# Three steps of the mix without a scan, the last scan behind it, skip and z gate moved off VectorE

## The chip, the cores and the metric

One core of a Trainium2 chip runs the whole program in one launch. It has TensorE (matmuls and transposes, writes PSUM), VectorE, ScalarE and GpSimd (element by element), and SyncE, which issues most transfers. The metric is the device time of one execution. Three executions took 1715.37, 1715.57 and 1720.08 us, median 1715.57.

In the profile PE is TensorE, PEld its weight load, DVE VectorE, ACT ScalarE, POOL GpSimd, SP SyncE.

## The reference

Eight sequences of 1024 tokens with 128 features go through four layers, each followed by a residual sum and a layer norm. Cut to what matters here:

```python
x = layernorm(x + attn0(x))      # A: layer norm, unit rows, scores with 512 keys, (1 - arccos(s)/pi)^9, times q_weight
x = layernorm(x + ffn0(x))       # B: router, top 2 of 8 experts, all experts computed: sum_e gate_e * relu(x W1_e + b1_e) W2_e
x = layernorm(x + ssm(x))        # C: below
x = layernorm(x + switch_ffn(x)) # D: top 1 of 8 experts with a capacity of 128 tokens, gelu, back to the tokens

# C: xs and z are halves of x @ W_in; xs goes through a causal convolution of 4 taps and silu
dt = softplus(xs @ W_dt + b_dt)          # 256 channels x 1024 tokens
Bs = xs @ W_x                            # 16 states x 1024 tokens
h[n] = h[n] * exp(-A[n] * dt) + Bs[n]    # for each of 16 states, one scan along the tokens
y  = (sum_n h[n] + D * xs) * silu(z)     # "skip" is D * xs, "z gate" the product
out = y @ W_out
```

## The kernel before, in words

Channels lie on the 128 partitions, tokens along the free axis. C's 256 channels are two halves (d = 0, 1), so a sequence needs 32 scans of 128x1024, k = 0 to 31, the first 16 of them for d = 0. Scan k (line 1008) reads its decay exp(-A dt), made by ScalarE (line 707) into one of four buffers, and Bs, which TensorE spreads over the partitions into two PSUM banks (line 1329); it writes one of eight buffers of the tile `wide`. GpSimd adds each result onto the tile YX (line 575; the profile calls the tile XS, of which YX is a view). Only at k = 0 and 16 VectorE does it, with the skip in the same instruction (line 1021). Behind the last add of a half VectorE multiplies YX by the z gate (line 995). An instruction of one element, the "clear" (line 1025), stands behind the other scans: it releases GpSimd's add.

A **stage** works on several sequences at once. Its longest part, the **mix**, has 32 steps: for sequence b it computes layer B (line 1299 "up", ReLU on ScalarE, line 749, gate product on VectorE, line 1083, line 1320 "down"), and beside it the scans of sequence b-1, the first layer norm of A for sequence b+1 and the output sum and norm of D for sequence b-3 (`d_out`, from step 0 on). In step j of the mix scan j+2 stands ahead of the gate product; so steps 0 to 29 have a scan, and the last two have none. Two scans (`LEAD`) stand ahead of the mix, in the part called **lead** here: the delta products (line 1480), the Bs product (line 1486), its split into three bf16 parts (lines 1221 to 1230), the router's logits and gates (line 1175, then 937 to 955 and 1189 to 1195), and two scans. Behind the mix follow the four score products of A (line 1363), their clips (line 1134), the output product of C (line 1415), and the remaining layers.

Order is written out by hand: `schedule` calls `part(name, ...)` in one order, and each engine's block picks its instructions of that part; semaphores that count up tie the engines. Sequences 0 to 5 have all of this beside their scans, sequence 6 has no layer A beside it, and sequence 7's scans stand alone, with half of the adds done by TensorE. Where D's output sum is in the mix (`d_out`), the sum reads two SBUF tiles (line 1039).

## Time and profile before

| | |
|---|---|
| median of three executions | 1715.57 us |
| profiled execution, and its span | 1719.74 us, 1718.0 us |
| busy: VectorE, TensorE, ScalarE, GpSimd | 79%, 74%, 58%, 42% of the span |
| chain that ended last | TensorE 35%, "issue" 30%, VectorE 24%, ScalarE 8%, GpSimd 2% |
| scans | 584.2 us in 256 |
| GpSimd's adds | 451.1 us in 226, 276.4 us idle ahead of them |
| granted TensorE clock, mean | 0.87 of 2.4 GHz |

The shares are averages over stages with different limits. "Issue" is time in which an engine waited for nothing that the profile shows. The span is what lies between the first and the last instruction; the execution is 1.7 us longer. Every time below is of this one execution, and it is 4.2 us above the median.

### The profile page before, as it was taken

Reading aid. Unit: us, or ns where it says so; the run is one execution under the profiler, and the core shown is the slowest. Engines: PE = TensorE matmul, PEld = TensorE weight load, DVE = VectorE, ACT = ScalarE, POOL = GpSimd, SP = SyncE. Lnnn points to the kernel's source line nnn. Section 1 sums busy time; section 2 is a strip of 40 time slices with the busy share of each in tenths; the row PEclk is TensorE's granted clock in tenths of the full one; section 3 lists DMA queues with packets and bytes.
Section 4 is the critical chain, followed back from the end, with each engine's and each line's share of the span. In section 5 each row is a group of like instructions: output and inputs, shape, how many; then the busy total and the mean of one; then the engine's idle time right before and its main releaser. Section 6 shows DMA issues by size and latency. Waiting matters only on the chain.

```text
span 1718.0 us, 15989 instructions
## 1 busy us (share of the span) xinstructions
PE 1271.4 (74%) x5036; PEld 654.5 (38%) x5036; DVE 1358.0 (79%) x2442; ACT 1000.4 (58%) x1344; POOL 725.4 (42%) x446
## 2 busy tenths in 40 slices
PE   2289578857888788796788788877779687766533
PEld 1234332334225622472236322562237223551233
DVE  2543889997998799888989899879988898329821
ACT  3524766575667657675658666765767563455302
POOL 2001036714682466426651658146642664343311
PEclk9679879987999889998999789988999798787756
DMA  7000000001000100010000100010000000110001
GB/s 205 13 0 1 0 13 1 0 1 37 0 1 1 44 6 25 1 37 12 25 1 13 36 25 1 1 44 6 25 0 26 12 25 1 41 32 13 12 24 37
DMA packets 53333, 34.12 MB, mean 20 GB/s; under 512 B 7145, under 2 KB 50072, under 8 KB 53248
## 3 DMA queue, kind: packets, MB, share of 16 engines
q1 hardware_dynamic: 49152, 25.05, 5.2%
q0 software_dynamic: 4096, 8.05, 1.6%
q8 instruction: 40, 0.66, 0.2%
q14 instruction: 45, 0.37, 0.1%
HBM read 20.32 MB, written 13.11 MB: 19 GB/s over the span
## 4 chain that ended last, share of the span: by engine, by line
PE 35%; issue 30%; DVE 24%; ACT 8%; POOL 2%; DMA 1%; DVEq 0%; SPq 0%; POOLq 0%; ACTq 0%
PE PS L1299 6%; PE PS L1320 5%; PE PS L1480 4%; DVE wide L1008 4%; DVE hidden L1083 4%; PE PS L1433 3%; DVE bst L918 3%; PE PS L1363 3%; PE PS L1465 2%; DVE wide L1139 2%; PE PS L1538 2%; PE PS L1290 2%; DVE XS L1021 2%; PE PS L1486 2%; PE PS L1525 2%
## 5 line engine op out<-in xcount | busy, mean ns | idle before, releaser
L1008 DVE TENSOR_TENSOR_SCAN wide<-wide,PS 128x1024 f32<-128x1024 f32 x256 | 584.2, 2282 | 13.3 <-ACT wide L707 11.8
L575 POOL TENSOR_TENSOR XS<-XS,wide 128x1024 f32<-128x1024 f32 x226 | 451.1, 1996 | 276.4 <-DVE clear_of L1025 271.5
L1299 PE MATMUL PS<-XT,w1b_s 128*128 128x512 f32 x512 | 311.3, 693 | 0.0
L707 ACT ACTIVATE wide<-DT,nega 128x1024 f32<-128x1024 f32 x256 | 290.6, 1139 | 31.6 <-DVE wide L1008 28.0
L749 ACT ACTIVATE hidden<-PS,b_s 128x512 f32<-128x512 f32 x256 | 174.5, 683 | 200.9 <-DVE hidden L1083 156.9
L1320 PE MATMUL PS<-hidden,w2b_s 128*128 128x512 f32 x512 | 274.5, 619 | 4.8 <-DVE hidden L1083 4.8
L1083 DVE TENSOR_TENSOR hidden<-hidden,PS 128x512 f32<-128x512 f32 x256 | 168.9, 666 | 45.9 <-PE PS L1307 43.6
L1320 PEld LDWEIGHTS PS<-hidden,w2b_s 128*128 128x128 f32 x512 | 97.4, 195 | 129.8 <-issue 114.8
L1329 PE MATMUL PS<-bs3T,sel_bs 48*128 48x512 bf16 x512 | 107.0, 420 | 49.7 <-DVE wide L1008 47.1
L1307 PE MATMUL PS<-g3T,sel_gate 24*128 24x512 bf16 x128 | 51.1, 399 | 95.5 <-DVE hidden L1083 88.8
L611 POOL TENSOR_TENSOR DT<-DT,hidden 128x1024 f32<-128x1024 f32 x16 | 37.6, 2348 | 181.8 <-DVE X L930 140.0
L1299 PEld LDWEIGHTS PS<-XT,w1b_s 128*128 128x128 f32 x512 | 84.4, 203 | 71.7 <-issue 65.8
L1329 PEld LDWEIGHTS PS<-bs3T,sel_bs 48*128 48x128 bf16 x512 | 24.3, 94 | 193.4 <-DVE wide L1008 134.8
L1465 PE MATMUL PS<-XT,win_s 128*128 128x512 f32 x128 | 72.3, 720 | 31.3 <-DVE XS L1204 21.5
L1433 PE MATMUL PS<-qw,wide 128*128 128x128 f32 x512 | 65.5, 290 | 36.8 <-DVE wide L1150 36.8
L1307 PEld LDWEIGHTS PS<-g3T,sel_gate 24*128 24x128 bf16 x128 | 11.7, 91 | 195.4 <-DVE hidden L1083 164.5
L638 POOL TENSOR_TENSOR held_p<-bias_bc 128x1 f32<-128x1 f32 x8 | 1.5, 192 | 191.4 <-DMA slot_y<-Y 191.4
L631 POOL DMA_INDIRECT slot_x<-X,put_i x64 | 70.1, 1095 | 20.1 <-issue 19.8
L1433 PEld LDWEIGHTS PS<-qw,wide 128*128 128x128 f32 x512 | 63.2, 205 | 38.9 <-DVE wide L1150 38.9
L1480 PE MATMUL PS<-XA,wdt_s 128*128 128x512 f32 x128 | 72.5, 719 | 0.0
L1538 PE MATMUL PS<-w2d_s,hidden 128*128 128x128 f32 x512 | 68.5, 280 | 5.3 <-ACT ZS L733 3.9
L1525 PE MATMUL PS<-XT,w1d_s 128*128 128x128 f32 x512 | 70.0, 285 | 1.4 <-ACT XT L869 1.4
(194 smaller groups left out, 2117.6 us busy)
## 6 DMA issues: line engine op xcount, KB each, us to landing
...
```

The lines of the kernel that those rows point to most:

```text
L575: g.tensor_tensor(out=YX[:, d, :], in0=YX[:, d, :], in1=HS[:, k % N_H, :], op=ALU.add)\
L707: s.activation(dA[:, k % N_A, :], DT[:, d, :], ACT.Exp, scale=nega[:, d, n_:n_ + 1])\
L749: s.activation(HR[:, j % 2, :], PS[:, Z0 + j % 2, :], ACT.Relu, bias=b1_s[:, e, f:f + 1]).then_inc(sems["relu_done"], 1)
L1008: v.tensor_tensor_scan(HS[:, k % N_H, :], dA[:, k % N_A, :], flat(PS[:, bank:bank + 2, :]), 0.0, ALU.mult, ALU.add)\
L1083: v.tensor_tensor(out=HG[:, j % 3, :], in0=HR[:, j % 2, :], in1=PS[:, GATE, :], op=ALU.mult).then_inc(sems["hg_done"], 1)
L1299: m.matmul(PS[:, Z0 + j % 2, :], w1b_s[:, e, f * P:(f + 1) * P], XT1[:, h * CH:(h + 1) * CH], start=True, stop=True).then_inc(sems["z_ps_d ...
L1320: m.matmul(PS[:, ACC, :], w2b_s[:, e, f, :], HG[:, j % 3, :], start=False, stop=(j % (E * NFB) == E * NFB - 1)).then_inc(sems["oB_acc_done ...
L1329: ins = m.matmul(PS[:, SPR + 2 * (k % 2) + h, :], sel_bs[rows, k % NS:k % NS + 1].to_broadcast([3 * NS, P]), bs3T[rows, :], start=True, st ...
L1433: ins = m.matmul(PS[:, 2 + h, r * P:(r + 1) * P], L1[:, h, i, r * P:(r + 1) * P], qw[:, i, :], start=(i == 0), stop=(i == NI - 1))
L1465: m.matmul(PS[:, in_bank(k), :], win_s[:, d * P:(d + 1) * P], XT2[:, h * CH:(h + 1) * CH], start=True, stop=True)\
L1480: ins = m.matmul(PS[:, 4 + NC_ * d + h, :], wdt_s[:, i, d * P:(d + 1) * P], XA[:, i, h * CH:(h + 1) * CH], start=(i == 0), stop=(i == ND - 1))
L1525: ins = m.matmul(PS[:, e % 2, f * P:(f + 1) * P], w1d_s[:, e, f * P:(f + 1) * P], XDT[:, e * P:(e + 1) * P], start=True, stop=True)
```

## The change

Eight edits, all in the order of work and in who does it:

1. `scans_beside` and `HOLDS`: steps 5, 7 and 9 of the mix hold no scan. Scan k stands in a later step, up to three; steps 10 to 31 hold scans 9 to 30, and scan 31 (`BEHIND`) stands behind the mix.
2. The skip is no longer fused with scans 0 and 16. ScalarE writes D * xs into YX ahead of the mix (`c_skip`), and GpSimd adds all 32 results.
3. The z gate is GpSimd's, behind the last add of each half (`Z_AT`: behind the adds of k = 23 and 31). Only sequence 7 keeps it on VectorE.
4. `d_out` starts at step 4 where one sequence has it: its sum in steps 5 and 7, four instructions each, its statistics in step 9; its norm on ScalarE from step 18.
5. The transposes of A's queries stand behind the mix, in banks 0 and 1, in halves, and not ahead of its last two down products; score products and down products are in another order, and the first scores read the first half alone.
6. In the lead both delta products run ahead of the Bs product, which waits for the ReLUs that free its bank.
7. GpSimd's first delta add waits for the split of Bs (`bs3_done`), the second for the gates (`g3_done`); the eight scatters of a sequence stand together between them.
8. Scan 0 stands ahead of the routing.

```diff
-        SCORES = (4, 6, 0, 4)
+        SCORES = (4, 0, 6, 4)
-        LEAD, EXTRA = 2, 0
+        LEAD, HOLDS = 2, (5, 7, 9)
+        Z_AT = (NS + NS // 2 - 1, NK - 1)
...
         def scans_beside(j):
-            before_j, after_j = (LEAD + n + min(n // 2, EXTRA) for n in (j, j + 1))
-            return range(before_j, after_j)
+            first_k = LEAD + j - sum(h < j for h in HOLDS)
+            return range(first_k, first_k if j in HOLDS else min(first_k + 1, NK))
+
+        BEHIND = range(LEAD + NJ - len(HOLDS), NK)
+        def d_at(d, n):
+            return 4 if len(d) == 1 else 10 * n
...
                 if has_c1:
-                    part("c_delta", c1, 0, a if has_a else None)
-                    part("c_bs", c1, 0)
+                    part("c_delta", c1, 0)
...
                     part("c_delta", c1, 1)
+                    part("c_bs", c1, 0)
...
+                if has_c1:
+                    part("scan_ahead", c1, range(0, LEAD // 2))
                 if has_d and not inline:
-                    part("d_scatter", i, 0)
+                    part("d_scatter", i)
                 if has_a:
                     part("b_route", a, 0)
                 if has_c1:
-                    part("scan_ahead", c1, range(0, LEAD // 2))
+                    part("c_skip", c1)
                     part("c_soft", c1, 1, a if has_a else None)
-                if has_d and not inline:
-                    part("d_scatter", i, 1)
...
             def add_state(c, k, shared=False):
...
+                for d in range(ND):
+                    if not shared and k == Z_AT[d]:
+                        pool.wait_ge(sems["y_sum_done"], raised("y_sum_done", c, NS * (d + 1)))
+                        g.tensor_tensor(out=YX[:, d, :], in0=YX[:, d, :], in1=ZS[:, d, :], op=ALU.mult)\
+                            .then_inc(sems["yz_done"], 1)
...
-                    if a is not None and d == 0:
-                        pool.wait_ge(sems["x1_done"], raised("x1_done", a, 1))
+                    if d == 0:
+                        pool.wait_ge(sems["bs3_done"], raised("bs3_done", b, 1))
                     elif a is not None:
-                        pool.wait_ge(sems["vB"], raised("vB", a, 12))
+                        pool.wait_ge(sems["g3_done"], raised("g3_done", a, 1))
...
+                elif what == "c_skip":
+                    act.wait_ge(sems["xa_done"], raised("xa_done", b, ND))
+                    for d in range(ND):
+                        s.activation(YX[:, d, :], XA[:, d, :], ACT.Copy, scale=dsk[:, d:d + 1])\
+                            .then_inc(sems["skip_done"], 1)
+                    decay(b, 2)
...
                 d = k // NS
-                if k % NS == 0:
-                    v.scalar_tensor_tensor(out=YX[:, d, :], in0=XA[:, d, :], scalar=dsk[:, d:d + 1],
-                                           in1=HS[:, k % N_H, :], op0=ALU.mult, op1=ALU.add)\
-                        .then_inc(sems["clear_done"], 1)
-                else:
-                    v.memset(clear_of[:, :], 0.0).then_inc(sems["clear_done"], 1)
+                v.memset(clear_of[:, :], 0.0).then_inc(sems["clear_done"], 1)
...
+                    if h == 0 and b >= 2:
+                        act.wait_ge(sems["y_sum_done"], raised("y_sum_done", b - 2, NK))
```

**The lead on VectorE.** The first stretch is before, the second after: from the norm that gives x1 to the router's first reduction, in the lead of a sequence. `bsr` and `bs` are the split of Bs, `lg` the logits, `wide<-wide,PS` is a scan.

```order
L930 TENSOR_SCALAR X<-XL,mv,rstd 128x128 x8
L1227 CAST bs<-bsr 128x8x16
L1228 TENSOR_TENSOR bsr<-bsr,bs 128x128
L1230 CAST bs<-bsr 128x8x16
L1175 TENSOR_TENSOR lg<-PS,br_bc 128x64
L937 TENSOR_REDUCE m<-lg 128x8
```

```order
L955 TENSOR_SCALAR X<-XL,mv,rstd 128x128 x8
L1245 COPY bsr<-PS 128x128
L1247 CAST bs<-bsr 128x8x16
L1248 TENSOR_TENSOR bsr<-bsr,bs 128x128
L1251 CAST bs<-bsr 128x8x16
L1252 TENSOR_TENSOR bsr<-bsr,bs 128x128
L1254 CAST bs<-bsr 128x8x16
L1034 SCALAR_TENSOR_TENSOR wide<-wide,PS 128x1024
L1045 MEMSET clear_of 128x1
L1199 TENSOR_TENSOR lg<-PS,br_bc 128x64
L962 TENSOR_REDUCE m<-lg 128x8
```

All six instructions of the split now stand behind the norm, and scan 0 with a clear stands ahead of the logits; before, scan 0 and the skip stood behind the last `oh` of the routing.

**Steps 4 to 7 of a mix on VectorE.** `hidden<-hidden,PS` is the gate product of a step, `Y<-XD,gk,X` the sum of D. Before (steps 0 to 2, where it stood) and after:

```order
L1083 TENSOR_TENSOR hidden<-hidden,PS 128x512
L1039 SCALAR_TENSOR_TENSOR Y<-XD,gk,X 128x128 x2
L1025 MEMSET clear_of 128x1
L1008 SCALAR_TENSOR_TENSOR wide<-wide,PS 128x1024
L1083 TENSOR_TENSOR hidden<-hidden,PS 128x512
L1039 SCALAR_TENSOR_TENSOR Y<-XD,gk,X 128x128 x2
```

```order
L1034 SCALAR_TENSOR_TENSOR wide<-wide,PS 128x1024
L1104 TENSOR_TENSOR hidden<-hidden,PS 128x512
L1045 MEMSET clear_of 128x1
L1104 TENSOR_TENSOR hidden<-hidden,PS 128x512
L1059 SCALAR_TENSOR_TENSOR Y<-XD,gk,X 128x128 x4
L1034 SCALAR_TENSOR_TENSOR wide<-wide,PS 128x1024
```

Before, the clear stood behind the sum of its step. Now the clear of step 4 is ahead of step 5's product and sum, and no scan is between.

**The end of the mix on TensorE.** `hidden,w2b_s` is a down product, `g3T,sel_gate` a gate, `bs3T,sel_bs` a spread for a scan, `ident,XL` the transposes of the queries, `XT,knT` a pair of scores, `ident,SQ` the turn back of layer B. Before and after, from the last gate on:

```order
L1307 MATMUL PS<-g3T,sel_gate 128x512
L1283 MATMUL PS<-ident,XL 128x128 x8
L1320 MATMUL PS<-hidden,w2b_s 128x512
L1363 MATMUL PS<-XT,knT 128x512 x2
L1320 MATMUL PS<-hidden,w2b_s 128x512
L1363 MATMUL PS<-XT,knT 128x512 x2
L1320 MATMUL PS<-hidden,w2b_s 128x512
L1423 MATMUL PS<-ident,SQ 128x128 x8
```

```order
L1331 MATMUL PS<-g3T,sel_gate 128x512
L1353 MATMUL PS<-bs3T,sel_bs 128x512 x2
L1344 MATMUL PS<-hidden,w2b_s 128x512
L1353 MATMUL PS<-bs3T,sel_bs 128x512 x2
L1426 MATMUL PS<-ident,XL 128x128 x4
L1344 MATMUL PS<-hidden,w2b_s 128x512
L1426 MATMUL PS<-ident,XL 128x128 x4
L1391 MATMUL PS<-XT,knT 128x512 x2
L1344 MATMUL PS<-hidden,w2b_s 128x512
L1391 MATMUL PS<-XT,knT 128x512 x2
L1458 MATMUL PS<-ident,SQ 128x128 x8
```

Two spreads have come in; the transposes are split around a down product, and one down product fewer stands between the second scores and the turn back.

## Rows read from the trace of the kernel before

**Rows 1.** Groups of instructions: form, count | busy us, mean ns | idle us before.
```profile
L1008 DVE TENSOR_TENSOR_SCAN wide<-wide,PS 128x1024 f32<-128x1024 f32 x256 | 584.2, 2282 | 13.3 <-ACT wide L707 11.8 <-PE PS L1329 0.5 <-issue 0.4
...
L707 ACT ACTIVATE wide<-DT,nega 128x1024 f32<-128x1024 f32 x256 | 290.6, 1139 | 31.6 <-DVE wide L1008 28.0 <-POOL DT L611 3.6
...
L760 ACT ACTIVATE Y<-X 128x1024 f32<-128x1024 f32 x8 | 8.3, 1044 | 0.0
```

**Rows 2.** Stretches: length, busy PE, PEld, DVE, ACT, POOL (count); clock, DMA.
```profile
607.40:702.80 95.40, 82.21 (x208) 27.11 (x207) 94.59 (x142) 61.84 (x94) 64.37 (x32) 0.92 0.04 12
1351.40:1442.40 91.00, 80.37 (x201) 26.35 (x201) 90.25 (x122) 54.24 (x71) 57.55 (x29) 0.93 0.04 12
```

**Rows 3.** Timeline in mid-mix: start us, us, engine line op.
```profile
669.97 8.41 POOL L575 TENSOR_TENSOR XS<-XS,wide 128x1024 f32<-128x1024 f32 x4
...
674.60 0.66 DVE L1083 TENSOR_TENSOR hidden<-hidden,PS 128x512 f32<-128x512 f32 x1
...
677.39 2.07 DVE L995 TENSOR_TENSOR XS<-XS,ZS 128x1024 f32<-128x1024 f32 x1
```

**Rows 4.** Timeline, end of the same mix and first scores.
```profile
701.49 1.28 DVE L1083 TENSOR_TENSOR hidden<-hidden,PS 128x512 f32<-128x512 f32 x2 [0.47 <-PE PS L1307]
...
703.14 1.23 DVE L995 TENSOR_TENSOR XS<-XS,ZS 128x1024 f32<-128x1024 f32 x1 [0.36 <-POOL XS L575]
...
705.24 1.23 DVE L1134 TENSOR_SCALAR wide<-PS 128x1024 f32<-128x1024 f32 x1 [0.87 <-PE PS L1363]
...
709.81 3.60 PE L1363 MATMUL PS<-XT,knT 128*128 128x512 f32 x8
...
711.73 1.23 DVE L1134 TENSOR_SCALAR wide<-PS 128x1024 f32<-128x1024 f32 x1 [1.03 <-PE PS L1363]
```

**Rows 5.** Timeline of the lead ahead of this mix.
```profile
581.37 5.38 PE L1480 MATMUL PS<-XA,wdt_s 128*128 128x512 f32 x8
...
584.69 2.35 POOL L611 TENSOR_TENSOR DT<-DT,hidden 128x1024 f32<-128x1024 f32 x1 [3.44 <-DVE X L930]
...
590.04 0.98 POOL L631 DMA_INDIRECT slot_x<-X,put_i  x1 [0.30 <-issue]
...
591.06 0.22 DVE L1175 TENSOR_TENSOR lg<-PS,br_bc 128x64 f32<-128x64 f32 x1 [3.60 <-PE PS L1290]
...
594.65 2.29 DVE L1008 TENSOR_TENSOR_SCAN wide<-wide,PS 128x1024 f32<-128x1024 f32 x1 [0.46 <-ACT wide L707]
...
596.97 3.20 DVE L1021 SCALAR_TENSOR_TENSOR XS<-XA,dsk,wide 128x1024 f32<-128x1024 f32 x1
599.23 1.80 POOL L631 DMA_INDIRECT slot_x<-X,put_i  x1
...
603.97 1.01 ACT L830 ACTIVATE g3T<-PS 24x1024 bf16<-24x1024 bf16 x1 [5.29 <-PE PS L1445]
...
607.36 0.66 DVE L1083 TENSOR_TENSOR hidden<-hidden,PS 128x512 f32<-128x512 f32 x1
```

**Rows 6.** Clock by stretch, this lead and the next: columns as in Rows 2.
```profile
578.00:581.50 3.50, 3.50 (x34) 3.50 (x33) 3.40 (x22) 3.34 (x5) 2.64 (x3) 1.00 0.34 95
581.50:586.70 5.20, 5.20 (x11) 2.13 (x11) 5.01 (x13) 1.92 (x5) 2.01 (x1) 0.67 0.30 88
586.70:588.00 1.30, 1.30 (x17) 1.10 (x15) 0.72 (x2) 1.22 (x3) 1.15 (x3) 1.00 0.00 0
766.90:773.50 6.60, 6.60 (x10) 2.78 (x11) 5.72 (x14) 1.66 (x5) 3.08 (x3) 0.55 0.17 51
```

**Rows 7.** Timeline behind sequence 6's mix.
```profile
1445.05 3.74 PE L1415 MATMUL PS<-wout_s,XS 128*128 128x128 f32 x32
...
1450.97 1.28 DVE L1111 TENSOR_TENSOR Y<-PS,Y 128x512 f32<-128x512 f32 x2
```

**Rows 8.** Two lines of VectorE: count, shortest/median/longest ns, first and last start.
```profile
L1228 DVE TENSOR_TENSOR bsr<-bsr,bs x8: 293/2415/2418, 223.6 to 1527.9; 128x128 f32<-128x128 f32 x8
...
L1021 DVE SCALAR_TENSOR_TENSOR XS<-XA,dsk,wide x16: 1265/2060/3196, 235.6 to 1584.7; 128x1024 f32<-128x1024 f32 x16
```

171 lines of the change are left out of this document (93 added, 78 removed).

## The prediction

> **What bounds the kernel now.** I read the grouped instructions first, then the busy time by stretch, then the timeline of one mix, of its end and of the stage ahead of it. All seven mixes that carry scans are bound by VectorE: in the one from 607.40 to 702.80 it is busy 94.59 of 95.40 us, ScalarE 61.84, GpSimd 64.37, TensorE 82.21 at a mean clock of 0.92; the last one lasts 91.0 [rows 2]. The largest group is the scan, 256 of 2.28 us [rows 1]. One step is a scan and a gate product: from the product at 674.60 to the next VectorE instruction at 677.39 it takes 2.79 us, of which the product fills 0.58, the scan 2.21 [rows 3]. So what leaves VectorE in a mix shortens the kernel, until another engine is late. Behind the mix VectorE waits for TensorE's scores (0.87 and 1.03 us idle ahead of two clips) [rows 4]. In the stage ahead of the mix, the lead, the chain runs over TensorE's delta product (5.38 us), the router's logits at 591.06, then VectorE alone: routing, scan 0, skip, routing, scans 1 and 2, first gate product at 607.36 [rows 5].
>
> **Part 1, the lead (7 leads, sequences 0 to 6).** Before: the delta product ends at 581.37 + 5.38 = 586.75, the first gate product starts at 607.36, 20.6 us later [rows 5]. After, I count from W, the end of the Bs product, which is now last. VectorE's six splitting instructions come: the fifth takes 2415 ns in seven leads, beside GpSimd's first delta add, and 293 ns in the one where it stands alone [rows 8]. That add now comes behind them, so the six take at most 0.29 each: W+1.7. The first delta add now waits for them, 2.35 us: W+4.05. Decay 0, 1.14 [rows 1]: W+5.2. Scan 0, 2.28 [rows 1]: W+7.5; the logits are there before, at about W+4.3, as they were behind the delta product (591.06 - 586.75). First half of the routing, from 591.06 to 0.46 ahead of 594.65, 3.1: W+10.6. The skip (3.20 us at 596.97) is gone from VectorE; the second half of the routing takes what lies between its end and the two scans ahead of the gate product, 607.36 - 4.6 - 600.1 = 2.7: W+13.3. Scans 1 and 2, 2.3 each: the gate product at W+17.9. Gain 20.6 - 17.9 = 2.7.
> ScalarE gets two copies with a scale, 1024 wide, for which a plain copy of that size shows 1.04 [rows 1]. They lie between the exponential of the routing and the gate's transpose, where ScalarE last waited 5.29 us (603.97 [rows 5]), so they cost nothing; without that cover, 2.1.
> GpSimd issues eight scatters in one piece, 0.98 + 0.30 us each: from W+4.3 to W+14.6; the second delta add behind them, 2.35, ends at W+16.9, ScalarE's first ReLU, half as wide as the copy, some 0.6 later: W+17.5. So this new wait, with all of ScalarE's decays and ReLUs queued behind it, is just covered (0.4 us to spare). One scatter of 1.80 stands at 599.23 [rows 5]; half a microsecond more on the eight is already paid by the start of the mix.
> W itself moves. In before the clock is 1.00 during the Bs product, 0.67 in the second delta product behind it, 1.00 again in the transposes that follow [rows 6]; the second delta product thus takes 5.38, and 6.6 at a clock of 0.55 in two of the leads [rows 6], where the same eight instructions at full clock take 3.60. Now both delta products run ahead of the Bs product, so 1.8 us go (3.0 in two leads). The drop can come back in the x1 transposes and the logits, most of which scan 0 hides; I take 0.5 off. Bounds for this term: 0 and 3.0, and 2.1 lost if it all comes back (below). Leads: 5 x (2.7 + 1.8 - 0.5) + 2 x (2.7 + 3.0 - 0.5) = 20.0 + 10.4 = 30.4 us.
>
> **Part 2, the mix.** Gone from VectorE: one scan, 2.2 (it stands behind the mix now); the skip of k = 16, 1.2 (the shortest of the skips is 1265 ns [rows 8], a clear of 0.06 takes its place); the first z gate, 2.0 (2.07 us at 677.39 [rows 3]; 1.2 in sequence 6); the idle ahead of the last two products, 0.47 [rows 4], since scans now stand there: 5.9 us. Against it: steps 5, 7 and 9 have no scan, so there VectorE waits for TensorE. TensorE has 82.21 / 32 = 2.6 us of work a step. In sequences 0 and 1 steps 5 to 10 give VectorE 3 x 2.79 + 3 x 0.58 and some 2 us of statistics, 12.1, and TensorE 6 x 2.6 less three spreads, near 14: I take 1.5 us off. In sequences 2 to 6 the holds carry the output sum of the sequence two back: four two-input instructions in step 5, four in step 7, all normalisation statistics in step 9. Before, these stood ahead of the clear that releases GpSimd's add, so the two never met. Now the clear of step 4 comes first, the add (8.41 / 4 = 2.1 us, 669.97 [rows 3]) starts, and the sums come 0.6 us later. What that does is seen at the first z gate: 2.07 us beside an add that ends at 678.38, 1.23 with GpSimd idle at 703.14 [rows 3, 4]; also at the skip, 3.20 beside an add [rows 5] against 1.27 [rows 8]. So the sum waits until the add is done: 2.0 - 0.6 = 1.4 us, twice, 2.8. Bounds: 0 (the instructions slip in) and 4.0 (a second add slips in between). I take 2.8, plus 0.5 for steps 9 and 10.
> The Trainium skill's page "SBUF — State Buffer", section "Who interferes with whom", says that a VectorE instruction with two SBUF inputs and a GpSimd instruction that reads SBUF lock each other out for their whole length, and descriptor writing does not take the read side. By this rule the sums are held in full and the routing beside the eight scatters is not; without the rule the sum would be 14 us better. The rows on the z gate agree.
> Sequences 0, 1: 5.9 - 1.5 = 4.4 each. Sequences 2 to 5: 5.9 - 3.3 = 2.6 each. Sequence 6: 5.1 - 3.3 = 1.8. GpSimd gets 32 adds and 2 gates for 29 adds: 34 x 2.1 + 3 x 2.35 = 78.5 us of about 92, hidden. Its two affine steps come three steps later: 2.1 + 2.35 + 2.1 + 2.35 = 8.9 us behind scan 18, where ScalarE's square and the ReLU behind it are due four steps, 11.1 us, behind it and take 1.7: in time by half a microsecond.
>
> **Part 3, behind the mix.** Let T be the end of the gate product of step 30. The last product ends at T+2.85, the last scan at T+5.1. Eight score passes take 3.60 us (709.81 [rows 4]), so a product of two passes takes 0.9 and a pair of scores 1.8. TensorE turns the first half before T+0.5, the second by T+2.0; scores 0 wait for scan 30 (T+2.25), end T+4.1; the last down product, T+5; scores 1, T+6.8; the turn back, T+7.8; scores 2 from T+7.8, two microseconds to the clip: T+9.8. That is 6.95 behind the last gate product; before it is 711.73 - (701.49 + 1.28) = 8.96 [rows 4]. Gain 2.0 for each of six sequences, 12. The scan lies beside work of TensorE, so does the gate on GpSimd: add to T+7.2, gate to T+9.3, output product at T+11.6 only. The logarithms wait for the last add (T+7.2) and for the second clip (T+8.2): the clip decides, by one microsecond.
> In sequence 6 there are no scores in between. The output product, at 1445.05 before, 2.6 us behind the last gate product, now waits for scan, add and gate: 2.85 + 2.2 + 2.1 + 2.1 - 2.85 = 6.4 behind it, ends at 10.1, where VectorE came for it at 8.6 (1450.97) [rows 7]. Loss 1.8: sequence 6 gives 0 in all.
>
> **Part 4, the rest.** Sequence 7 has no mix beside its scans: skips 1.3 + 1.3, 2.6. The mix without scans: scores 0 stand behind one more product, -0.5.
>
> **The sum.** 30.4 + 2 x 4.4 + 4 x 2.6 + 0 + 12 + 2.6 - 0.5 = 63.7 us. The profiled execution took 1719.74 us (span 1718.0); minus 63.7 it is 1656.0. The median of the runs is 4.2 us lower: 1652.
>
> **The rivals.**
> A, the sums are not held: 5 x 2.8 = 14 us more gain, 1638. For it: each is an eighth of the z gate. Against: the z gate at 2.07 beside an add. Chance 0.15.
> B, the low clock comes back behind the Bs product, on transposes and logits. Some 3 of the 4.3 us up to the logits are TensorE's; at 1.2 GHz, the lower level, they double: W+7.2, the spread at W+7.8, and scan 0 starts there and not at W+5.2: 2.6 a lead, 2.1 more than I took off, x 7 = 15: 1667. For it: the drop follows the Bs product each time. Against: the clock is 1.00 in the transposes at 586.70 [rows 6]. The Trainium skill's page "TensorE: Matmul & The Clock Gate", section "PE-mode transpose", says that transposes do not count as activity that releases the clock; by it B is what happens, and what the change gives in W it takes back. Chance 0.17.
> C, the scatters take 1.80 + 0.30 each where they now lie together: the second delta add ends at W+23.5, the mix starts 6.2 later, six leads, 37 us: 1689. One of the eight takes 1.80 now, beside VectorE's skip, which is gone. Chance 0.05.
> D, TensorE swallows the gain in the mixes (its 82.21 us at clock 0.92 become over 90 if the clock is lower there): the 19 us of part 2 go, 1671. Chance 0.09.
> E, slower: GpSimd becomes the bound of the mix. Its place is the chain of adds onto one tile, with 34 instead of 29 links, which scans (eight later), the square of the next sequence and the logarithms wait for. It decides from (92.8 - 7.05) / 34 = 2.5 us a link, eats all gain at 2.8, and at 2.9 gives some 1725. For it: other GpSimd instructions of the size take 2.35. Against: this form takes 2.1, and GpSimd is idle a third of each mix. Chance 0.04.
> My forecast has 0.50, with its own range 1640 to 1666.
>
> **How the numbers follow.** Low end: A and no drop at all (14 + 3.5): 1634. High end: B with C at half (15 + 17): 1684; outside stay E, full C and a few mixtures. What a measurement can tell from no change is 0.3%, 5 us: faster is all but E and a C that meets D: 0.94; within 0.3% 0.02; slower 0.04.
>
> **What would show it.** In the profile after: mixes 2.6 us shorter for sequences 2 to 5 and 4.4 for 0 and 1, no instruction of GpSimd's chain over 2.4 us; the sums of steps 5 and 7 starting only where an add ends (A: right behind the product); 18 us from the Bs product to the first gate product; the second delta product at 3.6; the second clip pair 7 us behind the last product. I am wrong if ScalarE idles ahead of the first ReLU for over a microsecond, if VectorE idles for TensorE in mid-mix, or if the output product of sequences 0 to 5 waits for the gate.

## The result and the profile after

The changed kernel takes 1665.82 us (median of four executions, 1660.09 to 1668.04) where the kernel before, with one execution more than shown above, takes 1717.82: 0.9691 of before, 95% interval 0.966 to 0.9723. A second timing on another occasion gave 0.9669 (0.9645 to 0.9693). Forecast were 1652 us and a gain of 63.7; gained were 52 by the medians and 51.7 by the two profiled executions (1719.74 and 1668.04 us). The time lies in the stated range, 14 us above the predicted one and at the upper edge of the range given for the likeliest case (1640 to 1666). It is nearer to the 1667 of rival B.

From the page of the changed kernel, the scans as in [rows 1], and GpSimd's adds (form and count, then busy us, mean ns, idle us before):

```profile
L1034 DVE TENSOR_TENSOR_SCAN wide<-wide,PS 128x1024 f32<-128x1024 f32 x256 | 583.8, 2280 | 46.6 <-PE PS L1353 39.0
L587 POOL TENSOR_TENSOR XS<-XS,wide 128x1024 f32<-128x1024 f32 x242 | 483.1, 1996 | 229.8 <-DVE clear_of L1045 222.2
```

The scans themselves cost what they did. What is new is behind the bar: they waited 13.3 us before, and now 46.6, of which 39.0 for TensorE's spread. Nearly all of that is the first scan of the seven leads, 5.1 to 5.3 us each. It is the wait to look into.

To find where the gain is, I cut both profiles at the same marks in every sequence: the first delta pass, the first gate product and the last gate product. Sums over the sequences, in us:

| stretch | forecast | measured gain |
|---|---|---|
| leads (first delta pass to first gate product), 7 | 30.4 | 22.5 (2.5 to 2.8, 4.5 in two) |
| mixes (first to last gate product), 7 | 21.0 | 20.4 (5.3, 4.8, 1.4, 2.7, 2.7, 2.7, 0.7) |
| behind the mix, sequences 0 to 5 | 12.0 | 11.9 (0.1, 1.4, 3.8, 2.2, 2.1, 2.2) |
| behind the mix, sequence 6 | -1.8 | -3.7 |
| sequence 7 | 2.6 | 0.8 |
| first mix and what precedes it | -0.5 | -0.2 |

So the mixes and what stands behind them came out by the forecast in sum; the lead gave three quarters, and the two ends fell short.

The lead of sequence 4 in the changed kernel, from its timeline (start us, us, engine, line, operation; in brackets the idle time ahead and what ended it):

```profile
919.27 3.64 PE L1519 MATMUL PS<-wx_s,XA 128*128 128x16 f32 x32
...
924.76 2.35 POOL L629 TENSOR_TENSOR DT<-DT,hidden 128x1024 f32<-128x1024 f32 x1 [5.52 <-DVE bs L1254]
...
925.77 3.58 PE L1314 MATMUL PS<-wr_s,XT 128*128 128x8 f32 x16
927.14 2.19 ACT L724 ACTIVATE wide<-DT,nega 128x1024 f32<-128x1024 f32 x2
...
929.29 1.04 PE L1353 MATMUL PS<-bs3T,sel_bs 48*128 48x512 bf16 x4
930.01 2.29 DVE L1034 TENSOR_TENSOR_SCAN wide<-wide,PS 128x1024 f32<-128x1024 f32 x1 [5.33 <-PE PS L1353]
...
932.34 0.22 DVE L1199 TENSOR_TENSOR lg<-PS,br_bc 128x64 f32<-128x64 f32 x1
...
934.75 2.17 ACT L883 ACTIVATE XS<-XA,dsk 128x1024 f32<-128x1024 f32 x2
...
938.11 2.34 POOL L629 TENSOR_TENSOR DT<-DT,hidden 128x1024 f32<-128x1024 f32 x1 [0.68 <-DVE g L980]
...
942.54 0.66 DVE L1104 TENSOR_TENSOR hidden<-hidden,PS 128x512 f32<-128x512 f32 x1
```

W is 922.91, the end of the Bs product. The decay of scan 0 is done at about 928.3, but the scan starts at 930.01, W+7.1, because its spread stands in TensorE's queue behind the sixteen logit matmuls of 925.77, which take 3.58 us. The clock in this stretch (length, busy PE, PEld, DVE, ACT, POOL with counts; clock, DMA share, GB/s):

```profile
912.40:919.27 6.87, 6.87 (x18) 3.05 (x17) 5.73 (x27) 5.74 (x10) 5.31 (x6) 1.00 0.27 69
919.27:922.91 3.64, 3.64 (x35) 3.64 (x34) 2.31 (x11) 3.03 (x8) 0.00 (x0) 1.00 0.47 139
922.91:925.00 2.09, 1.19 (x12) 0.89 (x11) 1.56 (x6) 1.13 (x2) 0.24 (x1) 0.67 0.00 0
925.00:927.00 2.00, 2.00 (x14) 1.82 (x12) 0.00 (x0) 1.11 (x2) 2.00 (x1) 0.50 0.00 0
927.00:930.00 3.00, 3.00 (x16) 2.39 (x15) 0.00 (x0) 2.93 (x4) 2.29 (x4) 0.50 0.08 25
```

Compare [rows 6]: before, the stretch at 0.67 was the second delta product, and the transposes behind it ran at 1.00. Now both delta products have 1.00, and the low level, 0.50 of 2.4 GHz, lies on the turns (the transposes of x1 and Bs) and the logits.

### The profile page after: what moved, and what is told of

It reads as the page before. It is cut to its first block, busy times and chain, and to the rows that moved or that the text cites. A ratio compares the mean times of both kernels' runs of the same rounds, so it can differ in the third digit from the quotient of the medians.

```text
span 1666.3 us, 16085 instructions
## 1 busy us (share of the span) xinstructions
PE 1277.2 (77%) x5036; PEld 668.3 (40%) x5036; DVE 1303.2 (78%) x2428; ACT 1016.5 (61%) x1360; POOL 777.7 (47%) x476
## 4 chain that ended last, share of the span: by engine, by line
PE 38%; issue 26%; DVE 24%; ACT 6%; POOL 3%; DMA 1%; DVEq 0%; SPq 0%; POOLq 0%; ACTq 0%
PE PS L1323 7%; DVE wide L1034 5%; PE PS L1344 5%; PE PS L1468 3%; PE PS L1513 3%; PE PS L1500 3%; DVE bst L943 3%; PE PS L1391 3%; PE PS L1314 3%; DVE hidden L1104 2%; DVE wide L1163 2%; PE PS L1571 2%; PE PS L1353 2%; PE PS L1558 2%; PE PS L1519 1%
## 5 line engine op out<-in xcount | busy, mean ns | idle before, releaser
L1034 DVE TENSOR_TENSOR_SCAN wide<-wide,PS 128x1024 f32<-128x1024 f32 x256 | 583.8, 2280 | 46.6 <-PE PS L1353 39.0
L587 POOL TENSOR_TENSOR XS<-XS,wide 128x1024 f32<-128x1024 f32 x242 | 483.1, 1996 | 229.8 <-DVE clear_of L1045 222.2
L1344 PE MATMUL PS<-hidden,w2b_s 128*128 128x512 f32 x512 | 271.2, 612 | 10.1 <-DVE hidden L1104 9.8
L599 POOL TENSOR_TENSOR XL<-XL,lnw_bc 128x1024 f32<-128x1024 f32 x8 | 18.8, 2348 | 118.7 <-ACT XL L697 118.7
L648 POOL DMA_INDIRECT slot_x<-X,put_i x64 | 63.6, 994 | 21.0 <-issue 20.3
```

Source lines behind the costliest of these rows:

```text
L587: g.tensor_tensor(out=YX[:, d, :], in0=YX[:, d, :], in1=HS[:, k % N_H, :], op=ALU.add)\
L1034: v.tensor_tensor_scan(HS[:, k % N_H, :], dA[:, k % N_A, :], flat(PS[:, bank:bank + 2, :]), 0.0, ALU.mult, ALU.add)\
L1344: m.matmul(PS[:, ACC, :], w2b_s[:, e, f, :], HG[:, j % 3, :], start=False, stop=(j % (E * NFB) == E * NFB - 1)).then_inc(sems["oB_acc_done ...
```

## The experiments

Eleven kernels ran, each timed in three rounds beside the kernel before. Ratios are to the kernel before on the same chip; "the changed kernel" is 0.9691 and 0.9669 in its two timings. The kernels were timed on three occasions (experiments 1 to 4; 5, 6, 7 and 10; 8, 9 and 11), on which the median of the kernel before was 1716.0, 1720.1 and 1715.2 us. It alone moves by 0.003 of its time, so a difference of 0.003 between ratios of two occasions says nothing. Where an edit acts is read from the profile, at its place.

**1. Scan 0's spread amid the logits.** One part of the order on TensorE changed; `first_spread(c)` is `spread(c, 0)` behind the same two waits as before:

```diff
 def logits(...):
     for t in range(NT):
+        if c is not None and t == TPC:
+            first_spread(c)
...
-                        spread(b, 0)
```

> The changed kernel, with one edit in the lead: TensorE spreads Bs for scan 0 after the router's first eight logit matmuls, not behind all sixteen. In the changed kernel scan 0 starts 7.1 us behind the Bs product (930.01 against 922.91) at a granted clock of 0.50; its decay is there at 928.3, and only the spread (929.29), behind 3.6 us of logits at the low clock, is late. Theory L (low clock on turns and logits, and the spread queued behind them): scan 0 starts at once behind its decay, 5.4 us behind the Bs product, the logits still end ahead of scan 0's end, and each of 7 leads gets 1.5 to 1.7 us shorter: 11 us, about 1655 us against 1666. Rival G (the chain on GpSimd decides: second delta add behind the eight scatters, then the first ReLU): scan 0 starts 1.7 us earlier, but the first gate product at most 0.6 us: 4 us, about 1662.

Measured: 1656.40 us, 0.9645 (0.9625 to 0.9665). The same lead:

```profile
919.77 1.88 PE L1316 MATMUL PS<-wr_s,XT 128*128 128x8 f32 x8
921.14 2.19 ACT L724 ACTIVATE wide<-DT,nega 128x1024 f32<-128x1024 f32 x2
921.58 0.61 PE L1360 MATMUL PS<-bs3T,sel_bs 48*128 48x512 bf16 x2
922.12 1.87 PE L1316 MATMUL PS<-wr_s,XT 128*128 128x8 f32 x8
922.32 2.29 DVE L1034 TENSOR_TENSOR_SCAN wide<-wide,PS 128x1024 f32<-128x1024 f32 x1 [3.65 <-ACT wide L724]
...
934.79 0.66 DVE L1104 TENSOR_TENSOR hidden<-hidden,PS 128x512 f32<-128x512 f32 x1
```

The wait of scan 0 is now ended by its decay, at W+5.4 (the Bs product ends at 916.91 here), and the lead is 28.4 us long (28.6 in one) instead of 30.1, in all seven: theory L, and not GpSimd's chain. But 7 x 1.7 = 12 us were taken out, and the total fell by some 4 to 8 by the ratios. The rest went into mixes and behind them: in sequences 3 to 5 a mix took 93.1 to 93.4 us instead of 92.7 and what follows 55.7 instead of 54.7, so that the period stayed at 177.5 us with and without the edit.

**2. The Bs product between the delta products again.** TensorE's order delta, Bs, delta, as before the change, into bank 1 (the lines for the bank and for TensorE's part are left out here). The line moved is a part of every engine: on VectorE the first three instructions of the split now stand ahead of the norm that gives x1, so this is not an edit of TensorE alone.

```diff
                     part("c_delta", c1, 0)
+                    part("c_bs", c1, 0)
...
                     part("c_delta", c1, 1)
-                    part("c_bs", c1, 0)
```

> The changed kernel, with the Bs product put back between the two delta products (into another PSUM bank), nothing else. Theory L (the low clock follows the Bs product whatever comes next, and lasts as long as TensorE then does little): the second delta product takes 5.4 us again instead of 3.6, but the x1 turns, the Bs turns and the logits run at full clock again as in the kernel before; scan 0 starts about 5.7 us behind the place where the Bs product ends now, not 7.1, so each lead is 1.0 to 1.4 us shorter: 7 to 10 us, 1656 to 1659 us against 1666. Rival S (the low clock costs the lead nothing that the order of products could save): the 1.8 us of the slower delta product come on top, 7 leads 12 us longer, 1678; or, if the logits stay at low clock and only the split is hidden, about equal, 1664 to 1668.

Measured: 1658.33 us, 0.9659 (0.9639 to 0.9679). The same lead, the clock first (columns as above), then the timeline:

```profile
912.90:918.00 5.10, 5.10 (x10) 2.03 (x10) 3.55 (x14) 1.82 (x5) 1.29 (x1) 0.67 0.26 80
918.00:920.00 2.00, 1.47 (x17) 1.13 (x15) 0.00 (x0) 1.92 (x4) 1.85 (x3) 1.00 0.00 0
920.00:922.00 2.00, 1.63 (x15) 1.63 (x15) 0.00 (x0) 1.96 (x4) 1.39 (x2) 1.00 0.11 37
```

```profile
912.66 5.38 PE L1514 MATMUL PS<-XA,wdt_s 128*128 128x512 f32 x8
...
920.37 1.95 PE L1314 MATMUL PS<-wr_s,XT 128*128 128x8 f32 x16 [0.90 <-ACT XT L714]
...
922.26 0.60 PE L1353 MATMUL PS<-bs3T,sel_bs 48*128 48x512 bf16 x4
922.76 2.29 DVE L1034 TENSOR_TENSOR_SCAN wide<-wide,PS 128x1024 f32<-128x1024 f32 x1 [6.13 <-PE PS L1353]
```

With the Bs product in the middle the delta product behind it runs at 0.67 and takes 5.38 us, and the turns and logits run at 1.00, the logits in 1.95 us and not 3.58. With Bs last it is the other way round. So the low level comes near the end of the Bs product and falls on what stands behind it, be it a product of 512 columns or transposes. It doesn't come every time: in the lead of sequence 1 of this kernel the delta product behind Bs took 3.68 us at 1.00, as it did in sequence 7 of this kernel and of the kernel before. In four of the seven leads the first gate product comes 0.6 us earlier than in the changed kernel (29.5 us against 30.1), in the others 0.3 and 2.1 earlier and 1.0 later: less than expected, as ScalarE has the delta's ReLUs, turns, Bs copies and the decay in one row from 918.08 to 922.55. The lead that is 2.1 earlier is sequence 1's. Over a whole lead the two orders differ by half a microsecond, in favour of the old one: of the 1.8 us that the change took from the delta product, all was lost again in the turns and logits and in scan 0's wait. That the total came out in the 1656 to 1659 that theory L gave is luck: the leads are 3.7 us shorter in sum where 7 to 10 were expected, and the rest of the difference lies in the first period, in mixes and behind them.

**The same lead at both levels.** Four of the kernels below (experiments 4, 7, 8 and 9) have a lead with Bs last in which the low level began a little earlier, 0.2 to 0.4 us ahead of the Bs product's end, and ended behind the turns. Sequence 0 of experiment 4, whose edits touch neither this lead nor its mix, ends its Bs product at 222.16:

```profile
222.00:225.40 3.40, 3.28 (x20) 2.72 (x19) 1.56 (x6) 1.47 (x3) 1.39 (x1) 0.50 0.00 0
225.40:228.80 3.40, 3.34 (x22) 2.06 (x21) 1.22 (x1) 3.32 (x5) 0.96 (x1) 1.00 0.02 5
```

```profile
225.02 2.12 PE L1318 MATMUL PS<-wr_s,XT 128*128 128x8 f32 x16
...
227.58 2.29 DVE L1038 TENSOR_TENSOR_SCAN wide<-wide,PS 128x1024 f32<-128x1024 f32 x1 [3.65 <-ACT wide L724]
```

The logits take 2.12 us, scan 0 starts at W+5.4, ended by its decay, and the lead lasts 28.41 us; in the changed kernel's profile the same lead lasts 30.07. This is the price of the low level in a lead, without any edit in it: 1.7 us. Why it ends behind the turns in five such leads and lasts into the mix in all others that have Bs last is open.

**3. D's sums ahead of the clear.** Steps 4 and 6 instead of 5 and 7, the statistics still in step 9:

```diff
-            return 4 if len(d) == 1 else 10 * n
+            return 3 if len(d) == 1 else 10 * n
...
-                elif n == 5:
+                elif n == 6:
```

> The changed kernel, with D's output sums one step earlier, in steps 4 and 6 of the mix instead of 5 and 7: there they stand behind the scan's gate product and ahead of the clear that releases GpSimd's add; the statistics stay in step 9. Theory H (a two-input VectorE instruction waits until a GpSimd add of two SBUF tiles is done): the first of the four sums in each group takes 1.72 us now, 0.34 then; five mixes (sequences 2 to 6) get 2.8 us shorter, 14 us, about 1652 us. Rival T (TensorE is late in those steps, so VectorE's stall is only renamed): the sums take 0.34 us, but VectorE's gate products of steps 5, 7 or 9 wait for TensorE instead, and a mix gives 0 to 1 us: 1661 to 1666.

Measured: 1654.80 us, 0.9634 (0.9607 to 0.966). First steps 5 and 7 of sequence 4's mix in the changed kernel, VectorE and GpSimd:

```profile
954.04 1.27 DVE L1104 TENSOR_TENSOR hidden<-hidden,PS 128x512 f32<-128x512 f32 x2
954.65 0.06 DVE L1045 MEMSET clear_of<- 128x1 f32 x1
...
954.80 2.00 POOL L587 TENSOR_TENSOR XS<-XS,wide 128x1024 f32<-128x1024 f32 x1 [0.79 <-DVE clear_of L1045]
955.22 2.51 DVE L1059 SCALAR_TENSOR_TENSOR Y<-XD,gk,X 128x128 f32<-128x128 f32 x4
```

and steps 4 and 5 with the sums ahead:

```profile
951.44 0.66 DVE L1104 TENSOR_TENSOR hidden<-hidden,PS 128x512 f32<-128x512 f32 x1
952.02 1.13 DVE L1059 SCALAR_TENSOR_TENSOR Y<-XD,gk,X 128x128 f32<-128x128 f32 x4
...
953.10 0.06 DVE L1045 MEMSET clear_of<- 128x1 f32 x1
953.24 2.00 POOL L587 TENSOR_TENSOR XS<-XS,wide 128x1024 f32<-128x1024 f32 x1 [1.82 <-DVE clear_of L1045]
```

The four sums take 2.51 us when they come 0.4 us behind the start of an add, and 1.13 when they come ahead of it: 1.38 us, twice a mix, in all five mixes that have them. Theory H holds for the instructions. The mixes gained 2.8 (sequence 2) and 3.1 us (sequence 6), but 1.2 to 1.4 in sequences 3 to 5. These lost the rest ahead of the sums, in step 2 of the mix, to a wait for TensorE that they did not have in the changed kernel (sequence 2 had it in both):

```profile
945.85 0.69 DVE L1104 TENSOR_TENSOR hidden<-hidden,PS 128x512 f32<-128x512 f32 x1 [1.14 <-PE PS L1331]
```

So theory T is out: there is no new wait in steps 5 to 10. In the total it is 6 to 10 us by the ratios and not 14.

**4. The two ends.** Sequence 6's last z gate on VectorE, and in sequence 7 the decay of scan 2 ahead of the skip copies:

```diff
-                    if not shared and k == Z_AT[d]:
+                    if not shared and k == Z_AT[d] and not (c == NB - 2 and d == 1):
...
                 elif what == "c_skip":
...
+                    if b == NB - 1:
+                        decay(b, 2)
```

> The changed kernel with two edits at the two ends that gave less than forecast, each read in its own place. Sequence 6: the last z gate is VectorE's again (1.23 us alone) instead of GpSimd's (2.00). Output product now starts 6.5 us behind the last gate product and takes 5.4 us at a mean clock of 0.68; expected start 0.8 us earlier by the gate alone; and if the low clock comes from TensorE's idling in the wait, the product still takes over 4.5 us. Sequence 7: ScalarE makes the decay of scan 2 ahead of its two skip copies (1.13 us each); scan 2 waited 1.38 us for it, expected 0 then, unless the copies now hold up GpSimd's first add and, through it, nothing. Together 2 us, about 1664; if neither end is on the path, 1666.

Measured: 1658.78 us, 0.9658 (0.9633 to 0.9684). Each place by itself. In sequence 7 of the changed kernel scan 2 waits for its decay:

```profile
1491.94 2.29 DVE L1034 TENSOR_TENSOR_SCAN wide<-wide,PS 128x1024 f32<-128x1024 f32 x1 [1.38 <-ACT wide L724]
```

With the decay first the wait is gone, and from scan 0 to scan 31 it takes 87.0 us instead of 88.7. Sequence 6 gave nothing: the output product starts 5.7 us behind the last gate product instead of 6.5, but it still takes 5.5 us, and VectorE's gate, which waits for GpSimd's last add, stands ahead of B's norm in its queue, so the sum with Y ends at 13.2 us instead of 12.7. Both behind-the-mix times are 80.2 us. The median fell by more than the 1.7 us of sequence 7, but the intervals of the ratios overlap. In the profile 3.5 us of the difference are sequence 0's period, 168.5 us instead of 172.0, which these edits don't touch: it holds the lead shown above.

In the changed kernel sequence 6's end reads:

```profile
1392.25 2.00 POOL L592 TENSOR_TENSOR XS<-XS,ZS 128x1024 f32<-128x1024 f32 x1
1394.30 5.47 PE L1450 MATMUL PS<-wout_s,XS 128*128 128x128 f32 x32 [2.77 <-POOL XS L592]
```

and the clock in it:

```profile
1390.00:1394.30 4.30, 1.53 (x8) 1.05 (x6) 3.40 (x17) 0.53 (x1) 3.99 (x2) 0.86 0.00 0
1394.30:1399.70 5.40, 5.40 (x33) 5.40 (x34) 3.15 (x14) 0.51 (x2) 0.00 (x0) 0.68 0.00 0
```

The product starts where I said, 6.5 us behind the last gate product. It takes 5.47 us where it took 3.74 at a clock of 1.00 before [rows 7]; TensorE stood idle for 2.77 ahead of it and has 0.68 now. The Trainium skill's page "TensorE: Matmul & The Clock Gate", section "HAM oscillation — how this bites in real kernels", says of waits for transfers, when they are long, that they let the clock fall and that the work behind them starts at the low rate. The row shows the same behind a wait for GpSimd, and its price here is 1.7 us on top of the wait. Across the runs: with no idle time ahead of this product (before, experiments 6 and 11) it takes 3.74 us, with 2.0 to 4.0 us of it 5.5 to 6.8.

**5. A control.** The changed kernel unedited.

> The changed kernel once more, unedited, beside the next three on one chip: a control. The first time it was 1665.8 us (0.9691 of before). Its profile had three sequences with a period of 177.5 us each and two others at 177.1 and 172.5, and they differ only where TensorE's granted clock is low (behind the mix, in the input product: 11.2 to 13.8 us for the same work). Theory P (where the low clock falls is set by the phase in which a stage is reached, and small edits shift it): the control's median may lie some us off the first one, and its periods differ from those of the first profile in the same two places alone. Rival: the same median within 2 us, the same periods.

Measured: 1662.91 us, 0.9669 (0.9645 to 0.9693). All periods are those of the first profile to 0.05 us: the rival is right for the periods, and the medians differ by 2.9. But both profiled executions are among the longest of this kernel (1668.04 and 1667.53 us; the shortest took 1660.09 and 1659.58), so they don't show that its periods are always these. In experiment 4, with no edit there, sequence 0's period is 168.5 us and not 172.0.

**6. No steps without a scan.**

```diff
-        LEAD, HOLDS = 2, (5, 7, 9)
+        LEAD, HOLDS = 2, ()
```

> The changed kernel with the three steps without a scan taken out again: scans 2 to 31 in steps 0 to 29 as before, no scan behind the mix; all else stays. Theory V (VectorE bounds the mix, and behind the mix it has time): the scan comes back into the mix, 2.2 us, less some 0.5 us that VectorE waits in steps 5 to 10 now: a mix 1.7 us longer, nothing shorter behind it; seven mixes, 12 us: 1678 against 1666. Rival N (the steps without a scan cost in TensorE's waits what the scan gives behind the mix): 1664 to 1668. Rival M (the first scores get ahead too, as scan 31 is out of their way): mix 1.7 longer, but 1 us less behind it: 1671.

Measured: 1671.71 us, 0.972 (0.9696 to 0.9745), 8.8 us above the control. None of the three theories says it rightly; that rival M has the total (1671) is luck, as its terms are not those measured. The mixes of sequences 0 and 1 are 2.6 and 1.9 us longer, sequence 3's by 1.0, and those of 2 and 4 to 6 by -0.1 to -0.9: there the scan has come back, but D's sums no longer meet an add, since a scan stands between; the first of each four takes 0.34 us again. And behind the mix, where I expected nothing or a gain, the clips come later. VectorE in sequence 3:

```profile
865.51 1.29 DVE L1104 TENSOR_TENSOR hidden<-hidden,PS 128x512 f32<-128x512 f32 x2 [0.47 <-PE PS L1331]
870.09 1.22 DVE L1158 TENSOR_SCALAR wide<-PS 128x1024 f32<-128x1024 f32 x1 [3.29 <-PE PS L1391]
872.59 1.22 DVE L1158 TENSOR_SCALAR wide<-PS 128x1024 f32<-128x1024 f32 x1 [1.28 <-PE PS L1391]
```

VectorE waits 3.29, 1.28 and 0.17 us; in the changed kernel, with a scan behind the mix, it has no wait at the first clip and 0.59 and 0.17 at the next two, and the fourth clip starts 10.1 us behind the last gate product instead of 11.8, in all six sequences. The last scan stands in time that VectorE has to spend anyway, until TensorE's scores come; why these come later without it, no run takes apart. In sequence 6, which has no scores, the steps without a scan cost: mix and what follows take 165.6 us without them, 170.4 with.

**7. The z gates on VectorE again,** beside scan 24 and behind the last scan; the first lines are GpSimd's, and the other half of `gate_z` stays for sequence 7 alone:

```diff
-                for d in range(ND):
+                for d in range(0):
                     if not shared and k == Z_AT[d]:
...
             def gate_z(c, d, shared):
-                if not shared:
-                    return
...
+                if shared:
```

> The changed kernel with both z gates on VectorE again (the first beside scan 24, the second behind GpSimd's last add), all else stays. Theory V: the first costs each mix its 2.07 us (1.2 in sequence 6, where it met no add). The second now stands ahead of the first clip of the scores: GpSimd's last add ends 4.4 us behind the last gate product, the gate takes 1.23, so the first clip, which starts at 2.3 now, comes at 5.7, and the fourth some 1 to 3 us later than now. Sequences 0 to 5: 2.1 + 1 to 3 each, sequence 6 about 1.2 less 0.8: 19 to 31 us, 1685 to 1697. Rival: the clips have that much slack, only the mix is longer: 13 us, 1679.

Measured: 1684.22 us, 0.9809 (0.9786 to 0.9832), 21.3 us above the control by the medians and 15.5 by the profiled executions; theory V gave 1685 to 1697. Sequence 3, behind the last gate product, which ends at 864.90:

```profile
869.35 1.23 DVE L1020 TENSOR_TENSOR XS<-XS,ZS 128x1024 f32<-128x1024 f32 x1 [2.11 <-POOL XS L587]
870.49 2.35 DVE L1157 TENSOR_SCALAR wide<-PS 128x1024 f32<-128x1024 f32 x2
```

VectorE waits for GpSimd's last add, then gates, and the first clip starts 5.6 us behind the last gate product (5.7 expected) instead of 2.3; what stands behind the mix gets 2.3 us longer (57.0 against 54.7 in sequences 4 and 5). The first gate takes 1.19 us and not 2.07, as in this order no add runs beside it, and the mixes of sequences 4 and 5 get 1.15 longer. Over all sequences mixes and what follows them are 17 us longer. So the move of the two gates, worth 15 to 21 us here, is the largest of the parts of the change that were taken out by themselves.

**8. Scan 0 behind the first half of the routing again.**

```diff
-                if has_c1:
-                    part("scan_ahead", c1, range(0, LEAD // 2))
...
                     part("b_route", a, 0)
                 if has_c1:
+                    part("scan_ahead", c1, range(0, LEAD // 2))
                     part("c_skip", c1)
```

> The changed kernel with scan 0 behind the first half of the routing again, where it stood before; all else stays. In the changed kernel the logits are out of TensorE at 929.3 in the lead of sequence 4 and scan 0 starts only at 930.0, since its spread stands behind them. Theory L (at the low clock scan 0 is late too, so putting it ahead of the routing hides nothing): without it ahead, the routing starts 3 us earlier (929.4 instead of 932.3), scan 0 behind its first half at 932.5: first gate product 0.3 to 0.6 us earlier, a lead 29.6 us from first delta pass to first gate product against 30.1; total within 4 us of the changed kernel. Rival (what was forecast: scan 0 lies in VectorE's wait for the logits, 2.3 us hidden): each lead 2 us longer, 14 us, 1678.

Measured: 1660.54 us, 0.9697 (0.9667 to 0.9727). In the lead of sequence 4 the logits are taken at W+6.5 instead of W+9.4, scan 0 starts 3.0 us later than in the changed kernel, and the first gate product comes 30.05 us behind the first delta pass, against 30.13. Scan 0 ahead of the routing gives nothing while its spread stands behind the logits: VectorE waits 5.3 us for it, or 4.7 us for the logits. At the full clock it gives nothing either: this run's sequence 0 had the low level end behind the turns, and its lead is 28.44 us, against the 28.41 shown above with scan 0 ahead. There VectorE waits 3.2 us for the logits or 3.65 for scan 0's decay, which is no sooner. What moving the spread (experiment 1) wins is the part of the wait that the low clock adds.

**9. An instruction too many in each lead.**

```diff
                     for k in c:
+                        if k == 1:
+                            v.memset(HS[:, 1, :], 0.0).then_inc(padded, 1)
+                            dve.wait_ge(padded, b + 1)
                         scan(b, k)
```

> The changed kernel with one idle instruction added in each of the eight leads: VectorE clears the buffer of scan 1 ahead of scan 1 and waits for that, 0.6 to 1.2 us each by its size against the instructions of 1024 columns in the trace, on the path that the routing and the scans set. Theory P (the period takes back part of a change in its length, since the low clock of TensorE falls elsewhere): the leads get longer by that, but the periods of sequences 3 to 5 stay near 177.5 us, as with the 1.7 us taken out of the lead, and what stands behind the mix gets shorter; total up by less than half of the sum of the added times. Rival (additive): each period and the total get longer by what was added, 5 to 9 us.

Measured: 1663.18 us, 0.9714 (0.9685 to 0.9744). By the ratios it is 4 to 8 us above the changed kernel, by the medians between 2.6 below and 0.3 above, and the intervals overlap: the total tells nothing. The added instruction takes 912 ns, and five of the seven leads are 1.2 us longer (31.32 for 30.12), 8 us if all had been. The two others, of sequences 0 and 5, are 29.6 and 29.7 us long, 0.4 shorter than in the changed kernel: there the low level ended behind the turns, and the logits took 2.1 and 2.0 us. The mixes behind give a part back, 84.6 and 85.6 in sequences 0 and 1 (86.7 and 86.8), 92.8 in sequence 2 (94.0), 88.9 in sequence 6 (90.2), but 93.0, 92.6 and 92.4 in 3 to 5 (92.7 each). In sequences 0, 2 and 6 it is the wait for TensorE in step 2 that is shorter (1.1, 1.2 and 1.4 us; 0, 0.3 and 0.4 here). The periods of sequences 3 to 5 are 177.3, 178.6 and 176.7. Neither theory is shown: part of the addition is absorbed place by place, as P says, and the total is too noisy to say how much.

**10 and 11. Edits together.** The first, third and fourth edit in one kernel:

> The changed kernel with three edits together: scan 0's spread amid the logits (alone: 7 leads 1.7 us shorter, total 0.9645 of before), D's sums ahead of the clear (alone: first sum 0.34 us, total 0.9634), and the two ends (alone 0.9658). If each gives its own gain, the leads give 12 us, the mixes 5 x 1.4 to 2.8 = 7 to 14, the ends 2: 21 to 28 us below the changed kernel, 1637 to 1645 us. Theory P (part of a gain is given back where the period brings the low clock onto the input product or the start of the mix, as with the first edit alone, where the mix and what stands behind it took 1.7 us more): 10 to 20 us, 1646 to 1656.

Measured: 1640.88 us, 0.9545 (0.9527 to 0.9563): 22 us below the control, where the three alone add up to some 12 to 23. It lies in the range for adding (1637 to 1645) and below the one of theory P (1646 to 1656), so together the edits give nothing back that the medians could show. Then with the steps without a scan and VectorE's z gate taken out of sequence 6:

> The changed kernel with scan 0's spread amid the logits, D's sums ahead of the clear, and scan 2's decay ahead of the skip copies in sequence 7, as in the combination before (0.9545), but with the steps without a scan only where the first scores of a later sequence stand behind the mix; sequences 6 and 7 have all scans in the mix, and the z gate of sequence 6 is GpSimd's. In the run without such steps sequence 6 took 89.4 us of mix and 76.2 behind it, with the output product at full clock from 2.6 us behind the mix; the combination took 86.5 and 78.6. Expected by adding: mix 88.5 to 89.5, 76.2 behind, together 0 to 0.6 us less than the combination: 1640 to 1641, the same. Rival (the mix of sequence 6 profits from the early sums here too): mix 86.5 to 87, total 2 us less.

Measured: 1641.28 us, 0.9567 (0.9551 to 0.9583), the same, as expected by adding: mix 89.3 and 75.7 behind it, 164.9 in all, against 86.5 and 78.6, 165.0. Neither is shown to be the better one.

## Why the prediction was right, and where it was not

**The lead: the step that failed is the price of the low clock.** I put the return of the low level at 0.5 us and scan 0 at W+5.2, as scan 0 would hide most of it. It is ahead of scan 0, not beneath it: the spread of scan 0 is queued behind the logits, which take 3.58 us at 1.2 GHz and 1.95 at 2.4 (experiments 1 and 2). Scan 0 started at W+7.1, and where the low level ended early, at W+5.4: the term is 1.7 us and not 0.5, and by that the lead's forecast fails. The rest of the lead was sized well: from the end of scan 0 to scan 1 5.6 us (3.1 + 2.7 forecast), two scans 4.6, the last scatter's end at W+14.5 (14.6), the second delta add at W+17.5 (16.9), the delta products at 3.6 again. That makes W+19.6 for the first gate product instead of W+17.9, less what W itself gave: 2.8 us a lead and 4.5 in two, where 4.0 and 5.2 were forecast, 8 us in all. It is the mechanism of rival B, to which I gave 0.17 and a total of 1667; B had the spread at W+7.8, and it came at W+6.4. That the total is within 2 us of B's is partly luck: the lead lacks 8 us and not 15, and 4 more are missing at the two ends.

The Trainium skill's page "TensorE: Matmul & The Clock Gate", section "PE-mode transpose", by which I priced B, says that transposes don't count as activity that releases the clock. The runs don't bear that out. In experiment 2 the transposes run at 1.00 and eight passes of 512 columns at 0.67, and in the lead shown behind experiment 2 the clock went up to 1.00 at 225.4, behind a stretch (from 222.00 on) in which TensorE did little but transposes. What the low level goes with is the Bs product. In sequences 0 to 6 of all profiles it began between 1.5 us ahead of that product's end and 2.1 behind it, with one exception (sequence 1 of experiment 2). "The drop follows the Bs product each time", as I wrote for B, is right for these seven leads; in sequence 7 of the kernel before there was no drop behind it. That its short passes are the cause isn't shown, as no run is without them.

**The sums held by an add: right.** Forecast 1.4 us, twice; measured 1.38, twice, and gone with the sums ahead of the clear. Rival A (0.15) is out. The routing's instructions with two SBUF operands are not held by the scatters beside them: they take 0.22 us each. What I had not said is that it is the step without a scan that brings sum and add together: in experiment 6 the sums stand behind the same clear, and a scan in between is enough.

**The mix: right in sum, partly by luck.** Sequences 3 to 5 gained 2.7 (2.6 forecast), though of the 3.3 us that I took off only 2.8 were there, and sequences 0 and 1 5.3 and 4.8 (4.4; of the 1.5 us that I took off for VectorE's waits in steps 5 to 10, 0.39 were there, in step 8), sequence 2 only 1.4, sequence 6 0.7 (1.8). The mix of sequence 2 starts with TensorE at 0.50 and 0.58 for 5 us, where sequence 3 has 1.00 after 2, and VectorE waits 1.2 us in its step 2, as it does in sequence 6 (1.4):

```profile
587.90:590.00 2.10, 2.10 (x5) 0.61 (x4) 1.83 (x4) 2.02 (x3) 2.00 (x1) 0.50 0.03 8
590.00:593.00 3.00, 3.00 (x6) 0.70 (x6) 3.00 (x4) 1.72 (x2) 2.76 (x2) 0.58 0.00 0
...
767.10:770.00 2.90, 2.90 (x10) 0.89 (x9) 2.90 (x4) 2.66 (x4) 2.65 (x2) 1.00 0.00 0
```

Rival D (TensorE swallows the mixes' gain) is out: in sequences 3 to 5 VectorE waits 0.3 us for TensorE in a mix, none of it in steps 5 to 10. So is rival E: no add of GpSimd onto the tile takes more than 2.01 us. I took the z gate in the mix at 2.0 because it stood beside an add before; put back into the changed order it takes 1.19 and costs 1.15.

**Behind the mix: right in the step, and scattered by the clock.** The third clip starts 6.73 us behind the last gate product (6.95 forecast, 8.96 before), in each of sequences 0 to 5, and their output product doesn't wait for the gate. But of the 2.2 us sequence 0 kept 0.1 and sequence 2 made 3.8. It is the input product of the next layer C: the same two batches of eight passes, TensorE in sequences 2 and 3 of the changed kernel:

```profile
698.00 5.40 PE L1500 MATMUL PS<-XT,win_s 128*128 128x512 f32 x8 [1.51 <-ACT XT L714]
705.58 3.70 PE L1500 MATMUL PS<-XT,win_s 128*128 128x512 f32 x8 [2.18 <-DVE XS L1228]
...
873.79 3.70 PE L1500 MATMUL PS<-XT,win_s 128*128 128x512 f32 x8 [1.50 <-ACT XT L714]
881.37 5.40 PE L1500 MATMUL PS<-XT,win_s 128*128 128x512 f32 x8 [3.88 <-DVE XS L1228]
```

In sequence 2 the low level falls on the first batch, which has 2.18 us to spare before VectorE frees the banks for the second, and costs nothing. In sequence 3 it falls on the second batch, and that costs 1.7. Which of the two it is changes between sequences and between kernels whose code is the same here; so an edit elsewhere adds or takes 1.7 us a sequence. That, with the wait in step 2 of the mix, is what the profiles show where a single edit gave less in total than at its place, and where the period of 177.5 us stayed under the first of them. What sets the place of the low level isn't shown.

**Sequence 6: right in the wait (6.5 us, 6.4 forecast), wrong in what follows it.** The product lasts 5.47 us, 1.7 more, behind TensorE's idle time; -3.7 instead of -1.8.

**Sequence 7: missed.** I called ScalarE's copies hidden. They are hidden in the seven leads, but sequence 7 has no routing to lie beside: 1.38 us of wait for scan 2. With that wait gone (experiment 4) sequence 7 has 2.1 of the 2.6 us from scan 0 to scan 31; without, 0.4, and 0.4 behind.

**What stays open:** the 22.5 us of the leads were not taken apart. Experiments 2 and 8 show that neither the new place of the Bs product nor that of scan 0 is in them, so they are likely to come from the skip and from GpSimd's delta adds with the scatters, which no run puts back; nor does one undo the order of the scores. And the single gains of experiments 1, 3 and 4 cannot be split exactly into the edit and the shifted clock.
